# Products over 64 or 16 rows padded to all 128 rows, and two carried products a quarter in place of four

## The chip, the cores and the metric

One Trainium2 chip, all 8 cores, one sequence of 512 tokens on each core, no traffic between the cores. The metric is device time in microseconds (us) of the slowest core. The kernel before takes 182.59 us (median of 3 runs, 182.45 to 182.88).

## What is computed

Each core computes a Mamba-2 style mixer and a mixture-of-experts layer for its sequence, both with layer norms and residuals:

```python
x = x + layernorm(mixer(layernorm(x)))      # x: 512 x 256
x = x + layernorm(moe(layernorm(x)))
# mixer: z, xBC, dt = split(u @ W_in); xBC = silu(causal conv of 4 taps); x, B, C = split(xBC)
#   4 heads of 128, state of 64; the state-space scan over x*dt with B, C and A*dt
#   y = (scan + x*D) * silu(z), normalised by its mean square, times norm_w; y @ W_out
# moe: 16 experts of width 176, the 4 best a token, weighted by softmax; plus a shared expert of 704 times a sigmoid
```

## The kernel before, in words

**Numbers.** The large products are made of float32r pieces: each operand is split into a high part (ScalarE) and a low part (the rest, on VectorE or GpSimd), and TensorE adds high x high, high x low and low x high (`three`, L1084 to L1086; the same for the down products, L1377 to L1379). The products of the scan are plain float32; one such call is two MATMUL instructions in the trace.

**The scan.** The 512 tokens are taken in 4 quarters of 128. For quarter q, VectorE makes `xs` (x times dt, L766), `mix` (scores times decay, L775), `bw` (B times decay, L783) and `ce` (C times the decay since the quarter's start, L794). TensorE sums within the quarter (`scan_inside`, L1239), adds what the state carries in (`scan_carried`, which calls `carried`, L1224) and makes the next state (`next_state`, L1267). The state has 64 entries a head. Heads 0 and 1 lie in rows 0 to 63 of `state` and `ce`, heads 2 and 3 in rows 64 to 127, so each of the four carried products contracts 64 rows. Between the two lower and the two upper ones the code runs another piece of work (`meanwhile`) and waits for the semaphore `lower_rows_done`. VectorE then adds the skip path (L812), gates (`yg`, L821), and TensorE projects (`project_out`, L1284). Two tokens' quarters at a time get the norms (`x1`, L850), the powers of which GpSimd takes, and are turned for the next layer (`turn_x2`, L1301; its high part ScalarE L576, its low part `xt_lo` VectorE L882).

**The mixture of experts.** Chunks c = 0 to 5 hold the shared expert, 6 to 27 the routed ones, 128 hidden columns each. The order is the table `STEPS`: steps 0 to 5 are the shared chunks for the first 256 tokens, 6 to 11 for the last 256, step s = 12 and up is chunk s - 6 for all 512. TensorE runs `up(s)`, then `down(s - 2)`. Between them lies the loop ScalarE silu (L609, L607), VectorE product with the routing weights (L995) and with the up half (L998, `hidden`), ScalarE high part (L619), VectorE low part (L1011). In its own order ScalarE splits a coming chunk's weights (L558) after each L619, and GpSimd makes their low part (L401). SyncE loads the raw chunks (L318) and the routing weights spread over rows (L336). Steps 5 and 11 are chunk 5, which has only 64 hidden columns: `h_hi` holds high parts in rows 64 to 127 and low parts in rows 0 to 63, the raw weights are loaded twice, and `down` makes one product over all 128 rows (L1374) and one over the 64 upper rows (L1375), for each of two quarters. The first routed chunk's weights are spread by TensorE itself (`spread_first`, L1406 and L1407, 16 rows: one an expert). In step 9 ScalarE copies the turned routing weights to SBUF (`comb_t`, L634); SyncE then stores them to memory and reads them back spread, before it issues the load of chunk 9 (step 15).

Every engine's order is written out by hand; the semaphores are explicit.

Of the kernel before, what the change touches and what calls it, by code (L numbers as in the profile page):

```python
# [7 lines left out]
SEQ, D_MODEL = 512, 256  # L8
# [98 lines left out]
def sandwich_kernel(nc, x, w_in, w_out, small_d, gates_w, moe_w, ident_d, causal_d, later_d, index_d, out):  # L107
# [44 lines left out]
    with whole:  # L152
# [34 lines left out]
        bc_act = alloc("bc_act", [STATE, SEQ])  # L187
        c_act = alloc("c_act", [P, SEQ])
# [15 lines left out]
        ce = [alloc(f"ce{i}", [P, 2, P]) for i in range(2)]  # L204
# [25 lines left out]
        comb_hi = alloc("comb_hi", [EXPERTS, SEQ], F32R)  # L230
        comb_lo = alloc("comb_lo", [EXPERTS, SEQ], F32R)
        first_expert = alloc("first_expert", [EXPERTS, P], F32R)
# [65 lines left out]
        with nc.Block() as block:  # L298
# [53 lines left out]
            def _(pool):  # L352
# [4 lines left out]
                nc.gpsimd.memset(f32(first_expert[:]), 0.0)  # L357
                nc.gpsimd.memset(ones[:], 1.0).then_inc(sem("rows_zero"), 1)
                pool.wait_ge(sem("rows_zero"), 1)
                nc.gpsimd.memset(f32(first_expert[0:1, :]), 1.0)  # L360
# [3 lines left out]
                pool.wait_ge(sem("constants_set"), 1)  # L364

# [91 lines left out]
            def _(act):  # L457
# [60 lines left out]
                nc.scalar.activation(bc_act[0:STATE, :], conv[0:STATE, BC, :], ACT.Silu).then_inc(sem("silu_b_done"), 1)  # L518

                def silu_c(half):  # L520

                    nc.scalar.activation(c_act[half * STATE:(half + 1) * STATE, :], conv[STATE:P, BC, :], ACT.Silu).then_inc(sem("silu_c_done"), 1)
# [20 lines left out]
                nc.scalar.activation(b_tok[:], p_btok[:, 0:QS * STATE].rearrange("p (q n) -> p q n", q=QS), ACT.Copy).then_inc(sem("b_tok_done"), 1)  # L543
# [87 lines left out]
                def turn_comb():  # L631
                    act.wait_ge(sem("comb_turned"), 1)
                    nc.scalar.activation(comb_hi[:], p_comb[0:EXPERTS, :], ACT.Copy).then_inc(sem("comb_hi_done"), 1)
                    nc.scalar.activation(comb_t[:], p_comb[0:EXPERTS, :], ACT.Copy).then_inc(sem("comb_t_done"), 1)  # L634
# [38 lines left out]
            def _(dve):  # L673
# [111 lines left out]
                def decay_c(q):  # L785

                    dve.wait_ge(sem("cum_done"), q)
                    if q == 1:
                        dve.wait_ge(sem("silu_c_done"), 2)
                    if q >= 3:  # L790
                        dve.wait_ge(sem("y_filled"), q - 1)
                        dve.wait_ge(sem("state_done"), q - 1)
                    started = p_cum[:, 0:2 * P].rearrange("p (g l) -> p g l", g=2)
                    nc.vector.tensor_tensor(ce[q % 2][:], started, c_act[:, tokens(q)].unsqueeze(1).to_broadcast([P, 2, P]), ALU.mult).then_inc(sem("ce_done"), 1)  # L794
                    nc.vector.tensor_copy(carry[q % 2][:].unsqueeze(2), started[:, :, P - 1:P]).then_inc(sem("carry_done"), 1)
# [175 lines left out]
                def split_comb():  # L971
                    dve.wait_ge(sem("comb_hi_done"), 1)
                    nc.vector.tensor_tensor(comb_lo[:], p_comb[0:EXPERTS, :], f32(comb_hi[:]), ALU.subtract).then_inc(sem("comb_lo_done"), 1)
# [107 lines left out]
            def _(pe):  # L1081
# [111 lines left out]
                for h in range(HEADS):  # L1193
# [3 lines left out]
                    if h == 0:  # L1197

                        pe.wait_ge(sem("silu_b_done"), 1)
                        for q in range(QS):  # L1200
                            last = nc.tensor.transpose(p_btok[:, q * STATE:(q + 1) * STATE], bc_act[0:STATE, tokens(q)], ident[0:STATE, 0:STATE])
                        last.then_inc(sem("btok_filled"), 1)
                    if h == 1:

                        pe.wait_ge(sem("silu_c_done"), 1)
                        pe.wait_ge(sem("dt_y_done"), 1)
                        for q in range(QS):
                            last = nc.tensor.matmul(p_cb[:, tokens(q)], bc_act[0:STATE, tokens(q)], c_act[0:STATE, tokens(q)], start=True, stop=True)
                        last.then_inc(sem("cb_filled"), 1)
                        log_decay(0)  # L1210
# [11 lines left out]
                def carried(q, h):  # L1222
                    c = q % 2
                    return nc.tensor.matmul(p_y[c][:, h * P:(h + 1) * P], state[state_rows(h), h % 2, :], ce[c][state_rows(h), h % 2, :], start=False, stop=True, skip_group_check=True)  # L1224
# [21 lines left out]
                def scan_carried(q, meanwhile=None):  # L1246

                    pe.wait_ge(sem("ce_done"), q)
                    pe.wait_ge(sem("state_done"), q)
                    carried(q, 0)  # L1250
                    carried(q, 1).then_inc(sem("lower_rows_done"), 1)
                    if meanwhile:
                        meanwhile()
                    pe.wait_ge(sem("lower_rows_done"), q)
                    carried(q, 2)
                    carried(q, 3).then_inc(sem("y_filled"), 1)
# [55 lines left out]
                scan_carried(1, lambda: log_decay(2))  # L1312
# [9 lines left out]
                scan_carried(2, lambda: log_decay_from_start(3))  # L1322
# [38 lines left out]
                def down(s, qs):  # L1361
# [6 lines left out]
                    for q in qs:  # L1368
# [4 lines left out]
                        if is_half(s):  # L1373
                            nc.tensor.matmul(dst, h_hi[s % H_SLOTS][:, tokens(q)], w_hi[slot_of(c)][:, D_OFF:D_OFF + D_MODEL], start=False, stop=False, skip_group_check=True)  # L1374
                            last = nc.tensor.matmul(dst, hh[:, tokens(q)], lo, start=False, stop=True, skip_group_check=True)  # L1375
# [123 lines left out]
```

## Time and profile before

| | |
|---|---|
| median of 3 runs | 182.59 us |
| the profiled execution's own time | 182.94 us |
| its span, slowest core (core 4) | 181.2 us; all cores 180.1 to 181.2 |
| TensorE busy | 170.5 us, 94% of the span |
| TensorE's weight loads busy | 145.8 us, 80% |
| VectorE, ScalarE, GpSimd busy | 109.0, 90.8, 83.3 us |
| granted clock of TensorE, by core | 0.989 to 0.998 of full speed |
| DMA queues | 19.61 MB, 108 GB/s over the span |

The span runs from the first to the last instruction of a core. Matmuls overlap in the pipeline, so the record of one (0.39 us for 512 columns) is longer than the distance to the next (0.23 us), and what a product costs is read from start to start. A shape 128\*128 is rows contracted by rows put out.

### The profile page before, as it was taken

What the parts mean: (1) busy time and instruction counts of PE and PEld (TensorE: products, weight loads), DVE (VectorE), ACT (ScalarE), POOL (GpSimd) and SP (SyncE); (2) the same over time, 40 slices, a digit from 0 to 9 for tenths busy, and PEclk for the clock granted to TensorE, in tenths of its full rate; (3) what the DMA queues carried; (4) which work ended last, traced back from release to release, by engine and by line L of the source; (5) the groups of instructions that cost most, each with busy time, mean ns of one, the idle gap of its engine ahead of it and who ended that gap; (6) DMA issues with size and microseconds to landing.
All of it is one profiled execution on the core that took longest, in us unless ns stands there. A gap on an engine that the chain in (4) does not pass through costs nothing.

```text
span 181.2 us, 2886 instructions; the slowest of 8 cores (180.1 to 181.2 us)
## 1 busy us (share of the span) xinstructions
PE 170.5 (94%) x1021; PEld 145.8 (80%) x1021; DVE 109.0 (60%) x247; ACT 90.8 (50%) x161; POOL 83.3 (46%) x77
## 2 busy tenths in 40 slices
PE   5899998998999999999999999999999999999970
PEld 4577677896789988988788888888888888888860
DVE  0569997678758469656357754554444554554473
ACT  3375999663733644583256454444444444443321
POOL 3295599746668400174255644444444444440011
PEclk9999999999999999999999999999999999999998
DMA  5880800002333310014758699677676797430003
GB/s 137 176 233 19 220 25 0 2 0 87 101 51 87 113 64 0 5 40 118 260 142 183 187 162 173 166 197 211 148 159 161 157 127 107 131 66 0 0 0 116
DMA packets 11215, 19.61 MB, mean 108 GB/s; under 512 B 1840, under 2 KB 4784, under 8 KB 11200
## 3 DMA queue, kind: packets, MB, share of 16 engines
q1 hardware_dynamic: 10768, 19.27, 44.9%
q10 hardware_dynamic: 432, 0.15, 0.4%
q8 instruction: 8, 0.13, 0.3%
q14 instruction: 7, 0.06, 0.1%
HBM read 18.86 MB, written 0.56 MB: 107 GB/s over the span
## 4 chain that ended last, share of the span: by engine, by line
PE 79%; DVE 6%; DMA 5%; ACT 3%; issue 2%; SPq 1%; POOLq 1%; DVEq 0%; POOL 0%
PE bank L1084 16%; PE bank L1086 15%; PE bank L1085 15%; PE bank L1377 6%; PE bank L1379 6%; PE bank L1378 6%; DMA win_raw<-in_W_in 5%; PE bank L1284 4%; PE bank L1224 2%; DVE conv L726 1%; PE bank L1239 1%; DVE win_hi L706 1%; PE bank L1267 1%; PE bank L1166 1%; PE bank L1219 1%
## 5 line engine op out<-in xcount | busy, mean ns | idle before, releaser
L401 POOL TENSOR_TENSOR w_lo<-win_raw,w_hi 128x768 fp32r<-128x768 f32 x15 | 27.7, 1848 | 35.6 <-ACT w_hi L558 35.0
L619 ACT ACTIVATE seg_hi<-bank 128x512 fp32r<-128x512 f32 (+2 forms) x34 | 17.8, 523 | 43.0 <-DVE bank L998 43.0
L401 POOL TENSOR_TENSOR win_lo<-win_raw,win_hi 128x768 fp32r<-128x768 f32 (+1 forms) x13 | 23.4, 1804 | 25.3 <-ACT win_hi L558 24.7
L1011 DVE TENSOR_TENSOR seg_lo<-bank,seg_hi 128x512 fp32r<-128x512 f32 (+1 forms) x32 | 19.4, 607 | 16.8 <-ACT seg_hi L619 16.5
L995 DVE TENSOR_TENSOR weighted<-bank,spread 128x512 f32<-128x512 f32 x22 | 15.2, 692 | 23.1 <-ACT bank L609 23.0
L1084 PE MATMUL bank<-xt_hi,win_hi 128*128 128x512 f32 (+1 forms) x76 | 28.1, 370 | 0.0
L1086 PE MATMUL bank<-xt_hi,win_lo 128*128 128x512 f32 (+1 forms) x76 | 27.8, 366 | 0.0
L1085 PE MATMUL bank<-xt_lo,win_hi 128*128 128x512 f32 (+1 forms) x76 | 27.6, 363 | 0.0
L1084 PE MATMUL bank<-xt_hi,w_hi 128*128 128x512 f32 (+1 forms) x72 | 26.2, 365 | 0.4 <-DVE xt_lo L882 0.4
L1085 PE MATMUL bank<-xt_lo,w_hi 128*128 128x512 f32 (+1 forms) x72 | 25.7, 357 | 0.0
L1086 PE MATMUL bank<-xt_hi,w_lo 128*128 128x512 f32 (+1 forms) x72 | 25.7, 357 | 0.0
L998 DVE TENSOR_TENSOR bank<-weighted,bank 128x512 f32<-128x512 f32 (+2 forms) x34 | 20.4, 601 | 6.1 <-ACT weighted L607 3.0
L609 ACT ACTIVATE bank<-bank 128x512 f32<-128x512 f32 x22 | 12.8, 584 | 12.1 <-PE bank L1086 12.1
L1377 PE MATMUL bank<-w_hi,seg_hi 128*128 128x256 f32 x60 | 17.0, 284 | 0.0
L1379 PE MATMUL bank<-w_hi,seg_lo 128*128 128x256 f32 x60 | 16.9, 281 | 0.0
L1378 PE MATMUL bank<-w_lo,seg_hi 128*128 128x256 f32 x60 | 16.8, 280 | 0.0
L1086 PEld LDWEIGHTS bank<-xt_hi,win_lo 128*128 128x128 f32 x76 | 14.3, 188 | 2.6
L1085 PEld LDWEIGHTS bank<-xt_lo,win_hi 128*128 128x128 f32 x76 | 14.3, 188 | 2.0
L1084 PEld LDWEIGHTS bank<-xt_hi,win_hi 128*128 128x128 f32 x76 | 14.3, 188 | 2.0
L1084 PEld LDWEIGHTS bank<-xt_hi,w_hi 128*128 128x128 f32 x72 | 13.6, 188 | 2.8 <-issue 0.9
L1086 PEld LDWEIGHTS bank<-xt_hi,w_lo 128*128 128x128 f32 x72 | 13.6, 188 | 2.1
L1085 PEld LDWEIGHTS bank<-xt_lo,w_hi 128*128 128x128 f32 x72 | 13.5, 188 | 1.6
(198 smaller groups left out, 345.9 us busy)
## 6 DMA issues: line engine op xcount, KB each, us to landing
win_raw<-in_moe SPq DMA_DIRECT2D x27, 384.0 KB, 4.4
spread<-comb_scratch SPq DMA_DIRECT2D x7, 256.0 KB, 7.7
spread<-comb_scratch SPq DMA_DIRECT2D x4, 224.0 KB, 4.4
spread<-comb_scratch SPq DMA_DIRECT2D x4, 192.0 KB, 6.3
spread<-comb_scratch SPq DMA_DIRECT2D x4, 160.0 KB, 5.1
x_in<-in_x SPq DMA_DIRECT2D x2, 256.0 KB, 4.3
win_raw<-in_W_in SPq DMA_DIRECT2D x2, 256.0 KB, 7.6
win_raw<-in_W_in SPq DMA_DIRECT2D x1, 512.0 KB, 8.9
```

The source lines that it names most:

```text
L401: nc.gpsimd.tensor_tensor(w_lo[slot_of(c)][:, w_cols(c)], raw[c % RAW_SLOTS][:, w_cols(c)], f32(w_hi[slot_of(c)][:, w_cols(c)]), ALU.subtr ...
L609: nc.scalar.activation(p_g[b][:], p_g[b][:], ACT.Silu).then_inc(sem("silu_g_done"), 1)
L619: nc.scalar.activation(h_hi[s % H_SLOTS][rows, cols], hidden_bank(s)[rows, cols], ACT.Copy).then_inc(sem("h_hi_done"), 1)
L995: nc.vector.tensor_tensor(weighted[b][:], p_g[b][:], spread[r % SPREAD_SLOTS][:], ALU.mult).then_inc(sem("weighted_done"), 1)
L998: nc.vector.tensor_tensor(hidden_bank(s)[rows, cols], weighted[b][rows, cols], hidden_bank(s)[rows, cols], ALU.mult).then_inc(sem("hidden_ ...
L1011: nc.vector.tensor_tensor(dst, hidden_bank(s)[rows, cols], f32(h_hi[s % H_SLOTS][rows, cols]), ALU.subtract).then_inc(sem("h_lo_done"), 1)
L1084: nc.tensor.matmul(dst, lh, rh, start=start, stop=False)
L1085: nc.tensor.matmul(dst, lh, rl, start=False, stop=False)
L1086: return nc.tensor.matmul(dst, ll, rh, start=False, stop=stop)
L1377: nc.tensor.matmul(dst, hh[:, tokens(q)], hi, start=(s == (0, EARLY)[q // PAIR] and q % PAIR == 0), stop=False, skip_group_check=True)
L1378: nc.tensor.matmul(dst, hh[:, tokens(q)], lo, start=False, stop=False, skip_group_check=True)
L1379: last = nc.tensor.matmul(dst, hl[:, tokens(q)], hi, start=False, stop=(s in (EARLY - 1, FIRST_ROUTED - 1, len(STEPS) - 1)), skip_group_ch ...
```

## The change

`c_act`, `ce`, `comb_hi`, `comb_lo` and `first_expert` get 128 rows, and `c_act` and `ce` twice the columns, with zeros where a product must add nothing. GpSimd sets these zeros once at the start. `c_act[:, 0]` holds C in the lower 64 rows and zeros above, `c_act[:, 1]` the reverse. So `ce` for a group g is block-diagonal: one product of `state[:, g, :]` with its 256 columns gives heads g and g + 2. Nothing is put between the carried products any more. The turning of B, the scores `p_cb`, the half steps' second product and the spreading of the first chunk's weights contract 128 rows too. `bc_act` now has silu of B and C together.

```diff
-        bc_act = alloc("bc_act", [STATE, SEQ])
-        c_act = alloc("c_act", [P, SEQ])
+        bc_act = alloc("bc_act", [P, SEQ])
+        c_act = alloc("c_act", [P, 2, SEQ])
-        ce = [alloc(f"ce{i}", [P, 2, P]) for i in range(2)]
+        ce = [alloc(f"ce{i}", [P, 2, 2, P]) for i in range(2)]
-        comb_hi = alloc("comb_hi", [EXPERTS, SEQ], F32R)
-        comb_lo = alloc("comb_lo", [EXPERTS, SEQ], F32R)
-        first_expert = alloc("first_expert", [EXPERTS, P], F32R)
+        comb_hi = alloc("comb_hi", [P, SEQ], F32R)
+        comb_lo = alloc("comb_lo", [P, SEQ], F32R)
+        first_expert = alloc("first_expert", [P, P], F32R)
...
-                nc.gpsimd.memset(f32(first_expert[:]), 0.0)
                 nc.gpsimd.memset(ones[:], 1.0).then_inc(sem("rows_zero"), 1)
                 pool.wait_ge(sem("rows_zero"), 1)
-                nc.gpsimd.memset(f32(first_expert[0:1, :]), 1.0)
...
                 pool.wait_ge(sem("constants_set"), 1)
+                nc.gpsimd.memset(c_act[:], 0.0)
+                nc.gpsimd.memset(f32(comb_hi[:]), 0.0)
+                nc.gpsimd.memset(f32(comb_lo[:]), 0.0)
+                nc.gpsimd.memset(f32(first_expert[:]), 0.0).then_inc(sem("pads_set"), 1)
+                pool.wait_ge(sem("pads_set"), 1)
+                nc.gpsimd.memset(f32(first_expert[0:1, :]), 1.0)
...
-                nc.scalar.activation(bc_act[0:STATE, :], conv[0:STATE, BC, :], ACT.Silu).then_inc(sem("silu_b_done"), 1)
+                nc.scalar.activation(bc_act[:], conv[:, BC, :], ACT.Silu).then_inc(sem("silu_b_done"), 1)
...
-                    nc.vector.tensor_tensor(ce[q % 2][:], started, c_act[:, tokens(q)].unsqueeze(1).to_broadcast([P, 2, P]), ALU.mult).then_inc(sem("ce_done"), 1)
+                    nc.vector.tensor_tensor(ce[q % 2][:], started.unsqueeze(2).to_broadcast([P, 2, 2, P]), c_act[:, :, tokens(q)].unsqueeze(1).to_broadcast([P, 2, 2, P]), ALU.mult).then_inc(sem("ce_done"), 1)
...
-                            last = nc.tensor.matmul(p_cb[:, tokens(q)], bc_act[0:STATE, tokens(q)], c_act[0:STATE, tokens(q)], start=True, stop=True)
+                            last = nc.tensor.matmul(p_cb[:, tokens(q)], bc_act[:, tokens(q)], c_act[:, 0, tokens(q)], start=True, stop=True)
...
-                def carried(q, h):
+                def carried(q, g):
                     c = q % 2
-                    return nc.tensor.matmul(p_y[c][:, h * P:(h + 1) * P], state[state_rows(h), h % 2, :], ce[c][state_rows(h), h % 2, :], start=False, stop=True, skip_group_check=True)
+                    pair = p_y[c][:].rearrange("p (j g l) -> p g j l", j=2, g=2)[:, g]
+                    return nc.tensor.matmul(pair, state[:, g, :], ce[c][:, g], start=False, stop=True, skip_group_check=True)
...
                     carried(q, 0)
-                    carried(q, 1).then_inc(sem("lower_rows_done"), 1)
-                    if meanwhile:
-                        meanwhile()
-                    pe.wait_ge(sem("lower_rows_done"), q)
-                    carried(q, 2)
-                    carried(q, 3).then_inc(sem("y_filled"), 1)
+                    carried(q, 1).then_inc(sem("y_filled"), 1)
...
-                scan_carried(1, lambda: log_decay(2))
+                scan_carried(1)
+                log_decay(2)
...
-                scan_carried(2, lambda: log_decay_from_start(3))
+                scan_carried(2)
+                log_decay_from_start(3)
...
-                            last = nc.tensor.matmul(dst, hh[:, tokens(q)], lo, start=False, stop=True, skip_group_check=True)
+                            last = nc.tensor.matmul(dst, h_hi[s % H_SLOTS][:, tokens(q)], w_lo[slot_of(c)][:, D_OFF:D_OFF + D_MODEL], start=False, stop=True, skip_group_check=True)
```

TensorE's order in the scan around quarter 1 before: `bank<-ce,state` are the carried products, `bank<-seg_hi,later_r` and the row after it `log_decay(2)`, `bank<-w_o,yg` the projection of quarters 0 and 1.

```order
L1239 MATMUL bank<-mix,xs 128x128 x4
L1224 MATMUL bank<-ce,state 128x128 x2
L1166 MATMUL bank<-seg_hi,later_r 128x512
L1167 MATMUL bank<-seg_lo,later_r 128x512
L1224 MATMUL bank<-ce,state 128x128 x2
L1284 MATMUL bank<-w_o,yg 128x256 x8
```

The same place now:

```order
L1245 MATMUL bank<-mix,xs 128x128 x4
L1230 MATMUL bank<-ce,state 128x2x128 x2
L1170 MATMUL bank<-seg_hi,later_r 128x512
L1171 MATMUL bank<-seg_lo,later_r 128x512
L1285 MATMUL bank<-w_o,yg 128x256 x8
```

Four products of 128 columns have become two of 256, all of them ahead of `log_decay(2)`; quarter 2 moves in the same way ahead of `log_decay_from_start(3)`.

GpSimd's order at the start before, up to the first power of the first layer norm (`rs<-ve,power`); TensorE's first product waits for the last `rows_r`:

```order
L353 MEMSET seg_hi 128x512
L355 MEMSET rows_r 128x128 x2
L356 MEMSET power 128x4
L357 MEMSET first_expert 16x128
L358 MEMSET ones 128x1
L360 MEMSET first_expert 1x128
L362 MEMSET rows_r 128x64 x2
L374 ISA
L374 TENSOR_TENSOR rs<-ve,power 128x2 x2
```

The same place now:

```order
L353 MEMSET seg_hi 128x512
L355 MEMSET rows_r 128x128 x2
L356 MEMSET power 128x4
L357 MEMSET ones 128x1
L360 MEMSET rows_r 128x64 x2
L363 MEMSET c_act 128x1024
L364 MEMSET comb_hi 128x512
L365 MEMSET comb_lo 128x512
L366 MEMSET first_expert 128x128
L368 MEMSET first_expert 1x128
L378 ISA
L378 TENSOR_TENSOR rs<-ve,power 128x2 x2
```

The two small memsets of `first_expert` have left the stretch before the last `rows_r`, and five memsets stand between it and the power.

## Rows read from the trace of the kernel before

**Rows 1.** TensorE's waits: waiting group, releaser, us in total, times, longest.

```profile
PE bank L1166 <- DVE x L850: 0.5, 1, 0.5
PE bank L1239 <- issue: 0.5, 1, 0.5
PE bank L1084 <- DVE xt_lo L882: 0.4, 1, 0.4
```

**Rows 2.** Timeline of TensorE, quarter 1: start us, us, engine line op.

```profile
32.88 0.71 PE L1224 MATMUL bank<-ce,state 64*128 64x128 f32 x4
33.52 0.50 PE L1166 MATMUL bank<-seg_hi,later_r 128*128 128x512 f32 x1
...
34.19 0.71 PE L1224 MATMUL bank<-ce,state 64*128 64x128 f32 x4
34.83 3.72 PE L1284 MATMUL bank<-w_o,yg 128*128 128x256 f32 x16
38.20 0.47 PE L1177 MATMUL bank<-seg_hi,rows_r 128*128 128x256 f32 x1
```

**Rows 3.** Timeline of VectorE at `ce` of quarter 2.

```profile
40.53 0.42 DVE L794 TENSOR_TENSOR ce<-bank,c_act 128x256 f32<-128x256 f32 x1
```

**Rows 4.** VectorE's group of `mix`: busy us, mean ns, idle before it.

```profile
L775 DVE TENSOR_TENSOR mix<-bank,cb 128x512 f32<-128x512 f32 x4 | 2.7, 686 | 0.6 <-ACT bank L510 0.6
```

**Rows 5.** Timelines of ScalarE and TensorE before the second layer starts.

```profile
44.18 0.60 ACT L572 ACTIVATE xn<-x,shift,rs 128x256 f32<-128x256 f32 x1 [0.91 <-DVE shift L875]
...
45.13 0.66 PE L1301 MATMUL bank<-ident,xn 128*128 128x128 f32 x4
```

**Rows 6.** Timelines of TensorE and VectorE, quarter 3 and its projection.

```profile
48.88 1.47 PE L1224 MATMUL bank<-ce,state 64*128 64x128 f32 x8
50.28 3.81 PE L1284 MATMUL bank<-w_o,yg 128*128 128x256 f32 x16
...
51.29 0.69 DVE L821 TENSOR_TENSOR yg<-bank,gate_z 128x512 f32<-128x512 f32 x1
```

**Rows 7.** Timeline of TensorE, the half step's down products.

```profile
86.34 0.28 PE L1374 MATMUL bank<-win_hi,seg_hi 128*128 128x256 f32 x1
86.55 0.38 PE L1375 MATMUL bank<-win_lo,seg_hi 64*128 64x256 f32 x1
86.86 0.39 PE L1374 MATMUL bank<-win_hi,seg_hi 128*128 128x256 f32 x1
...
87.83 0.39 PE L1085 MATMUL bank<-xt_lo,w_hi 128*128 128x512 f32 x1
88.06 0.39 PE L1086 MATMUL bank<-xt_hi,w_lo 128*128 128x512 f32 x1
```

**Rows 8.** Timelines of VectorE and TensorE where the first routing weights are spread.

```profile
78.14 0.67 DVE L973 TENSOR_TENSOR comb_lo<-bank,comb_hi 16x512 fp32r<-16x512 f32 x1
...
78.97 0.28 PE L1379 MATMUL bank<-win_hi,seg_lo 128*128 128x256 f32 x1
79.18 0.49 PE L1406 MATMUL bank<-comb_hi,first_expert 16*128 16x512 f32 x1
...
80.17 0.39 PE L1085 MATMUL bank<-xt_lo,w_hi 128*128 128x512 f32 x1
```

**Rows 9.** Timelines of ScalarE, GpSimd, TensorE: chunk 9, core 4.

```profile
88.38 0.85 ACT L558 ACTIVATE win_hi<-win_raw 128x768 fp32r<-128x768 f32 x1 [3.86 <-DMA win_raw<-in_moe]
...
89.30 1.85 POOL L401 TENSOR_TENSOR win_lo<-win_raw,win_hi 128x768 fp32r<-128x768 f32 x1 [5.54 <-ACT win_hi L558]
...
91.81 0.40 PE L1084 MATMUL bank<-xt_hi,win_hi 128*128 128x512 f32 x1
```

**Rows 10.** Timeline of ScalarE at the same split on core 2.

```profile
86.13 0.84 ACT L558 ACTIVATE win_hi<-win_raw 128x768 fp32r<-128x768 f32 x1 [2.49 <-DMA win_raw<-in_moe]
```

**Rows 11.** Timeline of GpSimd at the start.

```profile
0.74 0.53 POOL L353 MEMSET seg_hi<- 128x512 f32 x1 [0.29 <-POOLq L1490]
...
6.55 0.70 POOL L374 TENSOR_TENSOR rs<-ve,power 128x2 f32<-128x2 f32 x1 [4.37 <-DVE ve L686]
```

**Rows 12.** A stretch of the routed steps: length, busy us and count of PE, PEld, ...

```profile
110.00:173.00 63.00, 62.93 (x363) 54.88 (x361) 31.20 (x45) 26.54 (x42) 23.66 (x13) 1.00 0.59 125
```

More of the change, by code:

```diff
@@ L517, in _ @@
                 act.wait_ge(sem(f"conv_done{BC}"), 1)
-                nc.scalar.activation(bc_act[0:STATE, :], conv[0:STATE, BC, :], ACT.Silu).then_inc(sem("silu_b_done"), 1)
+                nc.scalar.activation(bc_act[:], conv[:, BC, :], ACT.Silu).then_inc(sem("silu_b_done"), 1)
                 def silu_c(half):
-                    nc.scalar.activation(c_act[half * STATE:(half + 1) * STATE, :], conv[STATE:P, BC, :], ACT.Silu).then_inc(sem("silu_c_done"), 1)
+                    nc.scalar.activation(c_act[half * STATE:(half + 1) * STATE, half, :], conv[STATE:P, BC, :], ACT.Silu).then_inc(sem("silu_c_done"), 1)
                 conv_start(4, 3)
@@ L542, in _ @@
                 act.wait_ge(sem("btok_filled"), 1)
-                nc.scalar.activation(b_tok[:], p_btok[:, 0:QS * STATE].rearrange("p (q n) -> p q n", q=QS), ACT.Copy).then_inc(sem("b_tok_done"), 1)
+                nc.scalar.activation(b_tok[:], p_btok[:].rearrange("p (q n) -> p q n", q=QS)[:, :, 0:STATE], ACT.Copy).then_inc(sem("b_tok_done"), 1)
                 silu_c(1)
@@ L632, in turn_comb @@
                     act.wait_ge(sem("comb_turned"), 1)
-                    nc.scalar.activation(comb_hi[:], p_comb[0:EXPERTS, :], ACT.Copy).then_inc(sem("comb_hi_done"), 1)
+                    nc.scalar.activation(comb_hi[0:EXPERTS, :], p_comb[0:EXPERTS, :], ACT.Copy).then_inc(sem("comb_hi_done"), 1)
                     nc.scalar.activation(comb_t[:], p_comb[0:EXPERTS, :], ACT.Copy).then_inc(sem("comb_t_done"), 1)
@@ L972, in split_comb @@
                     dve.wait_ge(sem("comb_hi_done"), 1)
-                    nc.vector.tensor_tensor(comb_lo[:], p_comb[0:EXPERTS, :], f32(comb_hi[:]), ALU.subtract).then_inc(sem("comb_lo_done"), 1)
+                    nc.vector.tensor_tensor(comb_lo[0:EXPERTS, :], p_comb[0:EXPERTS, :], f32(comb_hi[0:EXPERTS, :]), ALU.subtract).then_inc(sem("comb_lo_done"), 1)
                 def gate_shared(i):
@@ L1200, in _ @@
                         for q in range(QS):
-                            last = nc.tensor.transpose(p_btok[:, q * STATE:(q + 1) * STATE], bc_act[0:STATE, tokens(q)], ident[0:STATE, 0:STATE])
+                            last = nc.tensor.transpose(p_btok[:, tokens(q)], bc_act[:, tokens(q)], ident[:])
                         last.then_inc(sem("btok_filled"), 1)
@@ L1244, in scan_inside, with scan_carried @@
                         last.then_inc(sem("y_filled"), 1)
-                def scan_carried(q, meanwhile=None):
+                def scan_carried(q):
                     pe.wait_ge(sem("ce_done"), q)
```

## The prediction

> **What bounds the kernel now.** I read TensorE's waits first, then its timeline stage by stage, then for each place where it comes near to waiting the timelines of the engines that release it. TensorE is the bound: in the routed steps it is busy 62.93 of 63.00 us [rows 12], and its listed waits after the start are few. Three matter here [rows 1]: in the scan, 0.5 us before L1239 (the first decayed scores come from ScalarE and VectorE), 0.5 us before L1166 (for x1 of VectorE), 0.4 us before L1084 (for the low part of the turned activations). So in the scan the end is set by turns by TensorE and by a chain on VectorE, and afterwards by TensorE alone. A saving on TensorE counts only as far as nothing else becomes the last to arrive, so the slack at each meeting point decides.
>
> **What a product over 64 rows costs.** In the half step [rows 7] a product of 256 columns over 64 rows starts 0.21 us after the full one before it, the next full one 0.31 us later, and from the first L1374 (86.34) to L1085 (87.83) five steps take 1.49 us. Between two full products of 512 columns lie 0.23 us (87.83 to 88.06), so I take 0.12 for 256. All full, the five would take 4 x 0.12 + 0.23 = 0.71. Each change between a product over 64 rows and a full one thus costs about 0.2 us, the exposed weight load included. I take the excess as a cost of the changes. The other bound is that none of it goes (a rival below).
>
> **The parts of the change.**
>
> *Start.* GpSimd now sets 1024 + 512 + 512 + 128 columns on 128 rows and one small row. By the memset of 512 columns (0.53) that is under 2.4 us with 0.2 for the single row, and GpSimd stands idle 4.37 us before the first power [rows 11]: hidden, with 2 us to spare; without that cover each us over would delay the layer norm by as much. TensorE's warm-up starts two short memsets earlier and ends in a wait for the norm anyway: 0. What the turning of B and the scores save over 128 rows comes ahead of the first L1239, which waits 0.5 us for scores that ScalarE and VectorE deliver [rows 1]: 0 as well, since the saving only lengthens that wait.
>
> *Carried products, quarter 1.* Before: from 32.88 to 34.83, 1.95 us, with two full products in between [rows 2]. Now: four instructions of 256 columns. The nearest rows are L1284's, 16 instructions of this shape and type from 34.83 to 38.20, 0.21 each, so 0.84; then the two of `log_decay(2)`, 2 x 0.23, and 0.11 by which the first one's record (0.50) is longer than that of an L1085 in a stream (0.39) [rows 2, 7], since its weight load shows after products of another kind: 1.41. Saved 0.54. Low bound nothing (they keep their 0.16 an instruction of 128 columns), high bound 0.65 if that 0.11 goes too.
> At this place a rule speaks against the change. The rows show the eight old instructions of quarter 3 one after another, 1.40 us, 0.17 each [rows 6], with no overlap of the two halves. The Trainium skill ("TensorE: Matmul & The Clock Gate", section "Why this matters for your kernels") says that products over few rows in different row groups run side by side, and to slice them for it. By that rule the old quarter would cost about half of its rows, some 0.7, and the padded 0.84 would lose 0.14 a quarter; by the rows it gains. The trace does not agree with it here: the code holds the halves apart with a semaphore, and two products of one half follow each other.
>
> *`ce` is twice as wide.* It took 0.42 for 256 columns [rows 3]; the nearest operation of 512 columns out of PSUM with a spread operand takes 0.686 [rows 4]. So +0.27 on VectorE in each of quarters 1 to 3 (bounds 0 and 0.42). In quarter 1 TensorE does not wait at L1224 nor at the projection (neither is among its waits), and the longer VectorE work behind `ce` meets them with time to spare: it costs nothing there.
>
> *Quarter 2.* The projection ends 0.54 earlier, and statistics and state with it, but `ce` stands ahead of x1 on VectorE [rows 3]: x1, and L1166 which waits for it, come only 0.54 - 0.27 = 0.27 earlier. Then TensorE saves another 0.6 in the carried products (same pattern), which puts it ahead of its next supplier: the normalised rows `xn` of ScalarE end at 44.78, TensorE began to turn them at 45.13 [rows 5]. They come 0.27 earlier, at 44.51, so the turning starts then, up to 0.6 earlier (I take 0.57), and with it xt_lo and the first L1084 of the second layer.
>
> *Quarter 3.* `ce` adds 0.27 again ahead of the gating: VectorE is 0.57 - 0.27 = 0.30 early, while TensorE's eight instructions (48.88 to 50.28) become four of 0.84 and it is over 1 us early. The projection of quarter 3 waits for yg, which ends at 51.98 [rows 6]: it starts 0.30 earlier. **Gain out of the scan: 0.30 us**, for about 1.7 us taken off TensorE there. What is late next is VectorE.
>
> *First half step.* Five changes go, about 0.76 us. But the spreading follows: TensorE's last L1379 before it starts at 78.97, L1406 at 79.18, and `comb_lo`, which L1406 needs, ends at 78.81 [rows 8]. That copy hangs on a stretch in which VectorE goes from one routing operation to the next, so it does not come earlier than the scan's gain. TensorE, 0.76 earlier, stands 0.5 us waiting for it. From about 78.85 on, L1406, L1407, L1084 come at full rows: 0.10 for the first load (L1406's record of 0.49 against 0.39) and 3 x 0.23 to L1085, which starts at 79.64 in place of 80.17. Gain here some 0.52 in all (bounds 0.3, if the 16 rows cost nothing extra, and 0.6).
>
> *Second half step.* 1.49 - 0.71 = 0.78. Together 1.30 behind the scan's 0.30.
>
> *Where it stops.* Step 15 needs chunk 9. ScalarE waits 3.86 us for its load and splits it at 88.38, GpSimd finishes the low part at 89.30 + 1.85 = 91.15, and TensorE starts it at 91.81 [rows 9]: a slack of 0.66, of which I count 0.6. The load is issued after the routing weights have gone to memory and come back, and these hang on the same VectorE stretch. So it lands 0.30 earlier and no more, and of the 1.30 only 0.6 gets through; TensorE waits some 0.7 us before step 15. From there on the others have the time to get ahead: in the steps after it TensorE is the one that never rests [rows 12], so nothing else binds to the end.
>
> **The sum.** 0.30 + 0.60 = 0.90 us of some 3.5 us that go from TensorE's own time. The profiled execution took 182.94 (span 181.2 and 1.74 around it), so 182.04 for its like; the median of the runs stands 0.35 lower: 182.59 - 0.90 = 181.69, say **181.7**.
>
> **The rivals.**
> 1. *The load of chunk 9 does not bind.* The slowest core is the one whose load lands last: on core 2 the split began at 86.13, on core 4 at 88.38 [rows 9, 10]. That spread is traffic, and the next execution may have less of it. Then the whole 0.30 + 1.30 = 1.60 counts: 181.0. For it: core 2 shows how much sooner it can land. Against: the slowest one counts.
> 2. *VectorE takes back the scan's gain.* If the padded carried products save nothing and `ce` costs its 0.27 on the chains of quarters 2 and 3, the scan loses 0.54; the half steps still give 0.60: 182.5. Half of that: 182.1. Against it: L1284's 0.21 is the same shape.
> 3. *The excess is not the 64 rows'.* Then the change does not do what it says: no gain in the half steps either, and 0.54 lost: 183.1, **slower**. The point of decision is whether padded L1375 starts 0.12 or still 0.21 to 0.31 after its neighbour. For it: products over 128 rows of another kind show part of such a gap too, as L1177 after L1284, whose record is 0.47 long where L1374's of the same 256 columns is 0.28 [rows 2, 7]. Against: the excess appears at each change of rows and never between two full products of a kind.
> 4. *Chunk 9 lands later.* If it lands d us later, the gain is 0.90 - d; slower by over 0.2% needs d over 1.3. Chunks 10 and 11 could be issued closer behind it and share the queues; the two cores shown are 2.25 apart, so d of 0.5 is possible and 1.3 unlikely. 0.5 gives 182.2.
>
> **Chances.** Forecast 0.50 (its own range 181.3 to 182.1, by the load's landing), rival 1 0.20, rival 2 0.13, rival 3 0.07, rival 4 0.10. A measurement of this kernel tells about 0.2% from no change, 0.37 us: faster is below 182.22, slower above 182.96. Faster: 0.50 + 0.20, half of rival 2 and two thirds of 4: 0.84. Slower: most of rival 3 and a little of 4: 0.06. Same: 0.10. The range reaches from rival 1 to rival 2, 180.9 to 182.4, and leaves out rival 3 and the ends.
>
> **What would show it.** In the new profile the padded L1375 and its neighbours 0.12 us apart; four carried instructions 0.21 apart; `ce` at 0.69; VectorE's yg of quarter 3 ending about 0.3 earlier (relative to L1239 of quarter 0), TensorE idle before the projection of quarter 3; TensorE idle about 0.5 before the spreading and up to 0.7 before step 15, with the low part of chunk 9 ending just before; nothing after that. Wrong would be: no idle time before step 15 with 1.6 us gained, 64-row gaps that remain at 128 rows, or a memset that ends after the first power was due.

## The result, and the profile after

The changed kernel takes 181.24 us (median of 4 runs, 181.07 to 181.62), the kernel before 182.55 in the same comparison: ratio 0.9925, 95% interval 0.9904 to 0.9946. That is 1.3 us less, between 1.0 and 1.8. A second comparison on another chip gave 0.9926 (0.991 to 0.9942). The forecast was 181.7, with a range of 180.9 to 182.4.

TensorE's waits in the new profile (core 3; waiting group, releaser, us in total, times, longest), against [rows 1]:

```profile
PE bank L1170 <- DVE x L854: 0.8, 1, 0.8
PE bank L1285 <- DVE yg L825: 0.6, 1, 0.6
...
PE bank L1245 <- issue: 0.6, 1, 0.6
PE bank L1302 <- DVE xs L770: 0.6, 1, 0.6
...
PE bank L1088 <- DVE bank L1002: 0.4, 1, 0.4
PE bank L1088 <- DVE xt_lo L886: 0.4, 1, 0.4
PE bank L1409 <- DVE comb_lo L977: 0.3, 1, 0.3
```

These rows show where TensorE's saved time went. The two waits that it had in the scan besides the first, before `log_decay(3)` (L1170, was L1166, 0.5) and before the second layer (0.4), have become 0.8 and 0.4. Four are new: before the projection of quarter 3 (L1285), before the turning of the normalised rows (L1302), before the spreading (L1409), and before step 15 (the L1088 that waits for L1002, `hidden(13)`).

The scan on TensorE, against [rows 2, 6]:

```profile
32.02 1.03 PE L1230 MATMUL bank<-ce,state 128*128 128x256 f32 x4
32.70 0.58 PE L1170 MATMUL bank<-seg_hi,later_r 128*128 128x512 f32 x1
33.11 0.40 PE L1171 MATMUL bank<-seg_lo,later_r 128*128 128x512 f32 x1
33.35 3.62 PE L1285 MATMUL bank<-w_o,yg 128*128 128x256 f32 x16
...
40.62 0.47 PE L1170 MATMUL bank<-seg_hi,later_r 128*128 128x512 f32 x1 [0.78 <-DVE x L854]
...
43.80 0.66 PE L1302 MATMUL bank<-ident,xn 128*128 128x128 f32 x4 [0.55 <-DVE xs L770]
...
48.55 1.89 PE L1285 MATMUL bank<-w_o,yg 128*128 128x256 f32 x8
51.06 1.96 PE L1285 MATMUL bank<-w_o,yg 128*128 128x256 f32 x8 [0.62 <-DVE yg L825]
```

From the first carried product to the projection of quarter 1 it is 33.35 - 32.02 = 1.33 us, where it was 1.95. The four carried instructions together have a record of 1.03 us; one alone has 0.38 (the middle value of L1230), so they start (1.03 - 0.38) / 3 = 0.22 apart, as those of L1285 do. The projection of quarter 3 begins as one block and stands for 0.6 us in its middle.

VectorE's wider product of quarter 2, `xs` of quarter 3, and its gating of quarter 3:

```profile
38.95 0.68 DVE L798 TENSOR_TENSOR ce<-bank,c_act 128x512 f32<-128x512 f32 x1
...
43.06 0.68 DVE L770 TENSOR_TENSOR xs<-bank,dt 128x512 f32<-128x512 f32 x1
...
50.23 0.69 DVE L825 TENSOR_TENSOR yg<-bank,gate_z 128x512 f32<-128x512 f32 x1
```

0.68 in place of 0.42 [rows 3]. `xs` ends at 43.74, and TensorE begins to turn the normalised rows at 43.80: the code has `turn_x2(0)` wait for `xs_done` of quarter 3. yg ends at 50.92, just before the second half of the projection starts.

The second half step on TensorE, against [rows 7]:

```profile
84.65 0.28 PE L1377 MATMUL bank<-win_hi,seg_hi 128*128 128x256 f32 x1
84.77 0.28 PE L1378 MATMUL bank<-win_lo,seg_hi 128*128 128x256 f32 x1
84.89 0.28 PE L1377 MATMUL bank<-win_hi,seg_hi 128*128 128x256 f32 x1
85.00 0.28 PE L1378 MATMUL bank<-win_lo,seg_hi 128*128 128x256 f32 x1
85.13 0.39 PE L1088 MATMUL bank<-xt_hi,w_hi 128*128 128x512 f32 x1
85.36 0.39 PE L1089 MATMUL bank<-xt_lo,w_hi 128*128 128x512 f32 x1
```

84.65 to 85.36 is 0.71 us, where it was 1.49. Every product of 256 columns is followed 0.12 later by the next.

The spreading on VectorE and TensorE, against [rows 8]:

```profile
76.91 0.67 DVE L977 TENSOR_TENSOR comb_lo<-bank,comb_hi 16x512 fp32r<-16x512 f32 x1
...
77.10 0.28 PE L1382 MATMUL bank<-win_hi,seg_lo 128*128 128x256 f32 x1
77.73 0.47 PE L1409 MATMUL bank<-comb_hi,first_expert 128*128 128x512 f32 x1 [0.35 <-DVE comb_lo L977]
78.03 0.39 PE L1410 MATMUL bank<-comb_lo,first_expert 128*128 128x512 f32 x1
78.26 0.39 PE L1088 MATMUL bank<-xt_hi,w_hi 128*128 128x512 f32 x1
78.49 0.39 PE L1089 MATMUL bank<-xt_lo,w_hi 128*128 128x512 f32 x1
```

`comb_lo` ends at 77.58, TensorE has been done with the down product since 77.22, and L1409 starts at 77.73.

Chunk 9 on ScalarE, GpSimd and TensorE, with VectorE's product `hidden(13)`, against [rows 9]:

```profile
87.03 0.85 ACT L562 ACTIVATE win_hi<-win_raw 128x768 fp32r<-128x768 f32 x1 [3.89 <-DMA win_raw<-in_moe]
...
87.96 1.84 POOL L405 TENSOR_TENSOR win_lo<-win_raw,win_hi 128x768 fp32r<-128x768 f32 x1 [5.58 <-ACT win_hi L562]
...
89.13 0.70 DVE L1002 TENSOR_TENSOR bank<-weighted,bank 128x512 f32<-128x512 f32 x1
...
89.24 0.28 PE L1382 MATMUL bank<-w_hi,seg_lo 128*128 128x256 f32 x1
89.97 0.47 PE L1088 MATMUL bank<-xt_hi,win_hi 128*128 128x512 f32 x1 [0.45 <-DVE bank L1002]
```

The low part ends at 89.80 and `hidden(13)` at 89.83, and TensorE, which waits for both, starts step 15 at 89.97, 0.73 behind the last product where 0.12 would do: 0.61 lost. ScalarE splits chunk 9 and only then takes the silu that `hidden(13)` needs, so while it waits for the load (3.89 us here) both are late; on every core, before and after, the two end within 0.04 us of each other, `hidden(13)` never the earlier. The other cores' timelines show 0.58, 0.64 and 0.61 lost on cores 1, 5 and 7, 0.15 on core 4, and 0.03 or less on cores 0, 2 and 6.

Since each core starts at another moment, all kernels are compared from here on by distances on each core's own TensorE timeline, as medians over the cores: from the first decayed-score product (the first L1239) to the first product of step 1 after the scan (**scan**), from there to the second instruction of step 12 (**middle**, with the first half step and the spreading), and from there to the first product of step 15 (**last**, with the second half step). From there to the end of the last product the median is 83.5 to 83.6 us in every kernel of the table, so nothing behind step 15 takes a gain back.

| kernel | scan | middle | last | lost before step 15, by core | us against before, by ratio |
|---|---|---|---|---|---|
| before | 24.54 | 25.88 | 11.63 | none | |
| changed | 24.25 | 25.29 | 11.26 | 0 to 0.64 | -1.4 |
| changed, once more (after_again) | 24.25 | 25.29 | 11.00 | 0 to 0.63 | -1.3 |
| half_only | 24.54 | 25.48 | 10.91 | 0 to 0.54 | -1.0 |
| scan_only | 24.26 | 25.89 | 11.63 | none | -0.4 |
| load9_first | 24.26 | 25.29 | 10.88 | none | -1.8 |
| gate_first | 23.51 | 25.29 | 10.95 | 0 to 0.52 | -2.2 |
| gate_first_load9 | 23.52 | 25.31 | 10.89 | none | -2.6 |
| ce_narrow | 23.72 | 25.30 | 10.89 | 0 to 0.98 | one run |
| ce_late (cores 4 to 7) | 23.06 | 25.30 | 10.89 | none | -2.6 |
| both_again (cores 4 to 7) | 23.51 | 25.30 | 10.89 | none | -2.2 |
| grouped | 24.54 | 25.51 | 11.24 | 0 to 0.15 | one run |
| spread_only (cores 4 to 7) | 24.54 | 25.52 | 11.65 | none | one run |

In the profiled executions of ce_late, both_again and spread_only, all on one chip, cores 0 to 3 had a lower granted clock (0.965 to 0.98, the others 0.989 and up), and the kernel before took 183.25 there, so their distances are taken from cores 4 to 7 and their times are compared only with each other. The last column is (1 - ratio) x 182.5.

### The profile page after: what moved, and what is told of

Its sections match the earlier page's. It is cut to its first block, busy times and chain, and to the rows that moved or that the text cites. A ratio compares the mean times of both kernels' runs of the same rounds, so it can differ in the third digit from the quotient of the medians.

```text
span 179.3 us, 2864 instructions; the slowest of 8 cores (178.6 to 179.3 us)
## 1 busy us (share of the span) xinstructions
PE 166.5 (93%) x1009; PEld 144.6 (81%) x1009; DVE 108.8 (61%) x247; ACT 90.3 (50%) x161; POOL 85.3 (48%) x80
## 4 chain that ended last, share of the span: by engine, by line
PE 61%; DVE 11%; DMA 10%; issue 5%; ACT 5%; SPq 3%; POOL 2%; DVEq 1%; POOLq 1%; ACTq 0%
PE bank L1088 12%; PE bank L1090 12%; PE bank L1089 12%; PE bank L1380 6%; PE bank L1381 5%; PE bank L1382 5%; DMA win_raw<-in_W_in 5%; DMA win_raw<-in_moe 4%; PE bank L1285 3%; DVE bank L1002 2%; SPq L336 1%; DVE conv L730 1%; DVE seg_lo L1015 1%; PE bank L1245 1%; ACT seg_hi L623 1%
## 5 line engine op out<-in xcount | busy, mean ns | idle before, releaser
L1088 PE MATMUL bank<-xt_hi,win_hi 128*128 128x512 f32 (+1 forms) x76 | 28.2, 371 | 0.4 <-DVE bank L1002 0.4
L1088 PE MATMUL bank<-xt_hi,w_hi 128*128 128x512 f32 (+1 forms) x72 | 25.9, 360 | 0.4 <-DVE xt_lo L886 0.4
L1002 DVE TENSOR_TENSOR bank<-weighted,bank 128x512 f32<-128x512 f32 (+2 forms) x34 | 20.4, 601 | 5.9 <-ACT weighted L611 2.8
L1088 PEld LDWEIGHTS bank<-xt_hi,win_hi 128*128 128x128 f32 x76 | 14.3, 188 | 3.0 <-POOL win_lo L405 0.6
L1088 PEld LDWEIGHTS bank<-xt_hi,w_hi 128*128 128x128 f32 x72 | 13.6, 188 | 2.2 <-issue 0.5
```

What stands on the lines that cost most here:

```text
L1002: nc.vector.tensor_tensor(hidden_bank(s)[rows, cols], weighted[b][rows, cols], hidden_bank(s)[rows, cols], ALU.mult).then_inc(sem("hidden_ ...
L1088: nc.tensor.matmul(dst, lh, rh, start=start, stop=False)
```

## The experiments

**One part at a time.** half_only is the kernel before with one line changed:

```diff
-                            last = nc.tensor.matmul(dst, hh[:, tokens(q)], lo, start=False, stop=True, skip_group_check=True)
+                            last = nc.tensor.matmul(dst, h_hi[s % H_SLOTS][:, tokens(q)], w_lo[slot_of(c)][:, D_OFF:D_OFF + D_MODEL], start=False, stop=True, skip_group_check=True)
```

> The kernel before with the half steps' second down product over all 128 rows, nothing else. Theory (a change between 64 rows and 128 costs about 0.2 us, chunk 9 caps what gets through): from the first down product of a half step to the second instruction of the next step 0.71 us in place of 1.49, twice; at the first one only about 0.3 us gets past the low part of the routing weights, at the second all 0.78; on the cores with the latest chunk 9 a wait of up to 0.4 us before step 15. 0.7 to 1.1 us faster than before. Rival (half of the gain seen came from the start, by chance or by the memsets): the two half steps alone give under 0.5 us. Rival (the scan made most of it): the same.

Ratio 0.9943 (0.9929 to 0.9957), so 1.0 us, 181.28 against 182.34. The middle is 0.40 shorter, the last stretch 0.72, the scan not at all. Two half steps are most of what the change gives. The wait before step 15 is there on four cores (0.54, 0.35, 0.27, 0.08).

scan_only is the other piece: the changed kernel, in which the turning of B, the scores, the half steps and the spreading are as before.

```diff
-                            last = nc.tensor.matmul(dst, h_hi[s % H_SLOTS][:, tokens(q)], w_lo[slot_of(c)][:, D_OFF:D_OFF + D_MODEL], start=False, stop=True, skip_group_check=True)
+                            last = nc.tensor.matmul(dst, hh[:, tokens(q)], lo, start=False, stop=True, skip_group_check=True)
...
-        comb_hi = alloc("comb_hi", [P, SEQ], F32R)
+        comb_hi = alloc("comb_hi", [EXPERTS, SEQ], F32R)
...
-        bc_act = alloc("bc_act", [P, SEQ])
+        bc_act = alloc("bc_act", [STATE, SEQ])
...
```

> The changed kernel with only the scan's part kept (block-diagonal C, two carried products a quarter); turning of B, scores, spreading and half steps are as before. Theory: VectorE's wider product takes back half of what TensorE saves; from the first decayed-score product to the first product of step 1 24.25 us in place of 24.54, so 0.3 us faster than before, no wait before step 15, half steps at 1.49. Rival (the scan is worth its whole 1.7 us of TensorE time): 1 us or more. Rival (the wider product eats all): no change.

Ratio 0.9976 (0.9967 to 0.9986): 0.25 to 0.6 us. The scan is 0.28 shorter and nothing else moved. So the scan gives about 0.3 us, neither nothing nor the 1.7 us that it takes off TensorE.

spread_only pads only the operands of the two spreading products.

```diff
-        first_expert = alloc("first_expert", [EXPERTS, P], F32R)
+        first_expert = alloc("first_expert", [P, P], F32R)
...
```

> The kernel before with the spreading of the first routing weights over 128 rows, nothing else. Theory (the cost is in the change of rows, at 16 as at 64): from the last down product before it to the second instruction of step 12 0.82 to 0.9 us in place of 1.20; 0.3 to 0.4 us faster in the stretch, 181.9 to 182.1 in all. Rival (16 rows cost nothing extra, and only the half steps pay): 1.20 as before.

Its timeline of TensorE, on core 6:

```profile
78.03 0.28 PE L1382 MATMUL bank<-win_hi,seg_lo 128*128 128x256 f32 x1
78.15 0.39 PE L1409 MATMUL bank<-comb_hi,first_expert 128*128 128x512 f32 x1
78.38 0.39 PE L1410 MATMUL bank<-comb_lo,first_expert 128*128 128x512 f32 x1
...
78.85 0.39 PE L1088 MATMUL bank<-xt_lo,w_hi 128*128 128x512 f32 x1
```

0.82 us where 1.20 was: 16 rows cost at their two changes 0.38, what 64 cost. The time expected (181.9 to 182.1) did not come: the one run took 183.21, on the chip where the kernel before takes 183.25, so only the stretch speaks here.

**Is it the change of rows, or the 64 rows?** grouped is the kernel before, with the half step's products over 128 rows of both quarters first and then the two over 64.

```diff
-                            last = nc.tensor.matmul(dst, hh[:, tokens(q)], lo, start=False, stop=True, skip_group_check=True)
+                            if q % PAIR == PAIR - 1:
+                                for p in (q - 1, q):
+                                    last = nc.tensor.matmul(shared_cols(p), hh[:, tokens(p)], lo, start=False, stop=True, skip_group_check=True)
```

> The kernel before with the half step's four products in another order: both over 128 rows first, then both over 64. Theory (the cost is in the change of rows): two changes in place of four, so from the first of the four to the second instruction of the next step about 1.1 us in place of 1.49, and the two products over 64 rows start 0.12 apart. Rival (a product over 64 rows is slow by itself): 1.49 as before, and the second 64-row product starts 0.2 to 0.3 after the first. Total within 0.5 us of before.

Timeline of TensorE (the products over 64 rows are on L1377 here):

```profile
85.40 0.40 PE L1374 MATMUL bank<-win_hi,seg_hi 128*128 128x256 f32 x2
85.73 0.50 PE L1377 MATMUL bank<-win_lo,seg_hi 64*128 64x256 f32 x2
86.16 0.50 PE L1084 MATMUL bank<-xt_hi,w_hi 128*128 128x512 f32 x1
86.50 0.39 PE L1085 MATMUL bank<-xt_lo,w_hi 128*128 128x512 f32 x1
```

From 85.40 to 86.50 is 1.10 us: the same four products, still two over 64 rows, but two changes in place of four, and half of the 0.78 is gone. The rival, that a product over 64 rows is slow by itself, would have left 1.49 and is out.

One part of the expectation missed: the two over 64 rows do not stand 0.12 apart. All records of L1377 (shortest, median and longest in ns, two half steps):

```profile
L1377 PE MATMUL bank<-win_lo,seg_hi x4: 276/330/386, 69.2 to 86.0; 64*128 64x256 f32 x4
```

The first behind a change has a record of 0.38, the second only 0.28, and the two together take 0.50, so the second starts 0.50 - 0.28 = 0.22 behind the first. The cost of a change thus falls in two places: 0.09 ahead of the first product of another row count (0.21 from L1374 to L1375 in [rows 7], where full products stand 0.12 apart), and 0.10 to 0.11 between that product and its successor (0.22 here; 0.34 from L1084 to L1085 behind the last change, where a stream has 0.23). The second part is no sign of slow 64-row products, since the full L1084 pays it too. The weight loads show the second part:

```profile
86.16 0.19 PEld L1084 LDWEIGHTS bank<-xt_hi,w_hi 128*128 128x128 f32 x1
86.27 0.19 PEld L1085 LDWEIGHTS bank<-xt_lo,w_hi 128*128 128x128 f32 x1
86.50 0.19 PEld L1086 LDWEIGHTS bank<-xt_hi,w_lo 128*128 128x128 f32 x1
```

L1086's load starts with the product before it (L1085, 86.50), but L1084's load, the first behind the change, starts only with its own product (86.16).

A rule of the Trainium skill ("TensorEngine Tiling (Array Packing)", section "Key Properties") says that changing the tiling mode drains the engine, and going from tile to tile within a mode does not. The trace agrees with the first half, at 0.2 us a change; no run here shows the second, as a semaphore lies between the products over the lower and the upper rows.

The one run took 181.65 against 182.34, 0.7 less, where a total within 0.5 of before was expected; both half steps shortened, the middle by 0.37 and the last stretch by 0.39.

**The cap at step 15.** load9_first is the changed kernel with SyncE's order altered:

```diff
+                load_raw(W_SLOTS + RAW_SLOTS)
                 for r in range(1, SPREAD_SLOTS):
                     load_spread(r)
...
-                    if W_SLOTS + RAW_SLOTS + r < CHUNKS:
+                    if r and W_SLOTS + RAW_SLOTS + r < CHUNKS:
```

> The changed kernel, with the load of chunk 9 issued before the four loads of spread routing weights in place of after them. Theory (four cores wait 0.6 us for chunk 9 before step 15): chunk 9 lands 1.5 us or more earlier, that wait is gone on every core, and the slowest core is 0.3 to 0.6 us faster than the changed kernel: 1.6 to 1.9 us below before. Rival (the wait hangs on the ScalarE and VectorE loop or on the spread weights, not on the load): the wait stays or grows, no gain over the changed kernel.

Ratio 0.9903 (0.9889 to 0.9917), 1.8 us below before. The wait is gone on every core, and the last stretch is 10.85 to 10.89 on all of them. The low part of chunk 9 ends 56.9 us after the first decayed-score product, where it was 60.9 on the latest core of the changed kernel, so the load was what the wait hung on, for `hidden(13)` too: with the load early it ends 1.8 us ahead of step 15. The spread weights, which now come behind it, hold nobody up.

**The cap in the scan.** gate_first moves one VectorE operation of the changed kernel:

```diff
                 hidden(0)
-                hidden_low(0)
                 skip_path(3)
                 gate(3)
+                hidden_low(0)
```

> The changed kernel, with VectorE's skip path and gating of quarter 3 ahead of the low part of step 0 in place of behind it. Theory (the scan's saving on TensorE is held back by VectorE at yg of quarter 3, where TensorE waits 0.6 us): that wait goes, 0.5 to 0.75 us more gets out of the scan (about 23.6 us from the first decayed-score product to the first product of step 1, in place of 24.25), and the load of chunk 9 comes earlier with it: 180.5 to 180.8. Rival (TensorE's saving in the scan is lost elsewhere, in the norm's chain): no gain.

Ratio 0.988 (0.9866 to 0.9895), 2.2 us below before. The scan is 23.51, 0.74 shorter, and the wait for yg is no longer among TensorE's. It was VectorE's way to yg of quarter 3 that held that much of the scan's saving back.

ce_narrow leaves out part of the computation, what the state carries into heads 2 and 3, and makes only half of the block-diagonal C; GpSimd sets the other half to zero at the start:

```diff
+                for i in range(2):
+                    nc.gpsimd.memset(ce[i][:, :, 1, :], 0.0)
...
-                    nc.vector.tensor_tensor(ce[q % 2][:], started.unsqueeze(2).to_broadcast([P, 2, 2, P]), c_act[:, :, tokens(q)].unsqueeze(1).to_broadcast([P, 2, 2, P]), ALU.mult).then_inc(sem("ce_done"), 1)
+                    nc.vector.tensor_tensor(ce[q % 2][:, :, 0, :], started, c_act[:, 0:1, tokens(q)].to_broadcast([P, 2, P]), ALU.mult).then_inc(sem("ce_done"), 1)
```

> The changed kernel with only the first half of the block-diagonal C made in each quarter, 256 columns as before the change; what the state carries into heads 2 and 3 is left out (its half of the buffer stays zero). Theory (the wider product costs 0.27 us on VectorE's chain, in quarters 2 and 3): from the first decayed-score product to the first product of step 1 23.7 us in place of 24.25, 0.5 us, and L1170's wait for x1 is 0.3 shorter. Rival (VectorE's width is hidden): 24.25 as in the changed kernel.

The scan is 23.72, 0.53 shorter, twice 0.27, as expected. The wait for x1 (core 0) is 0.3 shorter, that for yg is still there:

```profile
PE bank L1287 <- DVE yg L827: 0.6, 1, 0.6
...
PE bank L1172 <- DVE x L856: 0.5, 1, 0.5
```

**A version that beats both.** gate_first_load9 has both moves.

> Both moves: gating ahead of the low part, and chunk 9's load ahead of the spread loads. Theory (both caps lifted, they add up): about 0.6 us from the one and 0.6 from the other over the changed kernel: 179.9 to 180.1, no wait before step 15. Rival (one cap hides behind the other): as the better of the two alone, about 180.5.

Ratio 0.9859 (0.9842 to 0.9877), 179.88 us against 182.35. It is below gate_first (180.14) and load9_first, though the difference from gate_first is within both intervals; in the stretches the two gains add up exactly, 23.52 and 10.89. both_again is the same kernel.

> Gating ahead of the low part and chunk 9's load first, once more, to stand beside ce_late on one chip: 179.8 to 180.0.

180.99 against 183.25, ratio 0.9881 (0.986 to 0.9902). The 179.8 to 180.0 expected did not come on this chip, on which the kernel before is slower too.

ce_late goes one step on, in VectorE's order and in TensorE's:

```diff
-                decay_c(2)
                 residual(0)
                 residual_stats(0)
                 norm_stats(0)
+                decay_c(2)
...
+                turn_x2(0)
                 next_state(2)
-                turn_x2(0)
```

> Both moves as above, and in the scan: VectorE makes C's block-diagonal product of quarter 2 behind the norm's statistics (while GpSimd takes the power) in place of ahead of x1, and TensorE turns the normalised rows ahead of the next state. Theory (what still holds back the scan is VectorE's chain through x1 and xn, 0.6 us of TensorE's wait before the turning): the wait for x1 shrinks to 0.2, the turning starts 0.5 earlier, and 0.4 to 0.6 us more gets out: 179.3 to 179.5. Rival (the carried products, now waiting for the late product, lose what x1 gains): 179.9, with a new wait of 0.6 before them.

Its waits on core 5:

```profile
PE bank L1231 <- DVE ce L799: 1.2, 1, 1.2
...
PE bank L1171 <- DVE x L855: 0.2, 1, 0.2
```

The wait for x1 is down to 0.2, but the carried products of quarter 2 now wait 1.2 us, and still the scan is 23.06 in place of 23.51: counted from the first decayed-score product, the normalised rows come 0.45 earlier than in both_again and the turning 0.4. The two moves were not made one at a time, so which of them the gain needs is not shown. In time 180.68 against 180.99, ratios 0.9858 (0.9837 to 0.988) and 0.9881: the stretch says 0.45 us, the times alone do not settle it.

## Why the prediction was right, and where it was off

Every step is compared by the distances above, before against changed.

- **Half steps at 0.71**: predicted, measured 0.71 in the second.
- **The cost is in the change of rows, 0.2 us each**: predicted; grouped and spread_only show it.
- **Start worth nothing**: the memsets end at 4.2 us and the first power starts at 5.12, because VectorE's `ve` comes then; the slack was 0.9 to 1.6 us by core, not the 2 forecast, since the input landed earlier than in the profile before. The first decayed-score product waits 0.6 us in place of 0.5 [rows 1]. The two profiled executions differ there by 0.45 us (median of the cores), which is chance: half_only and grouped, with the start of before, begin the scan as early (28.8 and 29.1, the changed kernel 29.0, before 29.5).
- **Carried products at 0.21 an instruction, `ce` +0.27**: measured 0.22 and 0.26. The group came to 1.33 where 1.41 was forecast, because the 0.11 for a weight load behind products of another kind was not there.
- **The gain of quarter 1, 0.54**: mis-sized. VectorE's `ce` of quarter 2 comes 0.82 us earlier on every core, counted from the first decayed-score product. The 0.54 was missing the 0.08 of the line above, and it was taken from the start of L1224 to the start of L1284, which leaves out what the changes cost outside these two: 0.09 ahead of the first and 0.10 behind the second. All four changes at 0.2 give the 0.8.
- **Quarter 2, x1 and the rows 0.27 earlier, the turning 0.57**: the second came for another reason than the one given. x1 and the normalised rows come 0.55 earlier (0.82 less the wider `ce`), twice the forecast. But the slack of 0.35 between `xn` (44.78) and the turning (45.13) [rows 5] did not exist, since the turning waits for `xs` of quarter 3 as well, and that ended at 45.08:

```profile
44.39 0.69 DVE L766 TENSOR_TENSOR xs<-bank,dt 128x512 f32<-128x512 f32 x1
```

The turning could therefore come only as much earlier as VectorE did, 0.55. That this is close to the 0.57 is luck: a gain put 0.28 too low, and 0.30 counted for a slack that was not there.
- **Gain out of the scan 0.30**: measured 0.29, and the place where it stops is the one named, yg of quarter 3. The last step, 0.57 less 0.27 for the next `ce`, is right (0.55 less 0.26), but it stands on the two errors above.
- **Middle 0.52**: measured 0.59. The step that was off is that the low part of the routing weights comes no earlier than the scan's gain. Counted from step 1 it started at 23.85 us before (78.14 - 54.29 on core 4) and 23.68 after (76.91 - 53.23 on core 3). In the kernel before, ScalarE's copy that it hangs on had waited for TensorE too, which the earlier TensorE resolved. Of these 0.17 some 0.1 went again, as L1409 starts 0.15 behind `comb_lo` where 0.04 was forecast. The five changes counted for the first half step are four.
- **The cap at step 15**: predicted 0.6 of the 0.78 plus 0.52, a wait of 0.7. Measured a loss of 0.58 to 0.64 on four cores, so these gain 0.97 to 1.06 us up to step 15, counted from the scan's start, and were forecast at 0.90. The other four lose 0 to 0.15 there and gain 1.45 to 1.67. The load is what it hangs on, as said, but by way of `hidden(13)` as much as of the low part, which the prediction did not name.
- **The size**: 0.90 forecast, 1.3 measured, inside the range, and the chance for "faster" was right. The term that was mis-sized is the cap, 0.60: I took core 4 of the one profile, which was both the latest to start and the latest to get chunk 9, for the slowest core of every run. In the new profile the three latest to start (cores 1, 2 and 5) lose 0.58, 0.03 and 0.64 there. The rest of the difference could also be nothing: the lower end of the ratio's interval is 1.0 us. Why the load lands at another time on each core stays open.

Of the rivals, the first (the load does not bind) holds on half of the cores, and load9_first shows what it is worth. The second (VectorE takes back the scan's gain) has its price right, 0.53 in ce_narrow, but TensorE's saving was larger than it. The third is refuted by grouped and by the 0.71 of the padded half steps. The fourth did not come.

The rule weighed in the prediction, that products over few rows in different row groups run side by side, was not tried: the code keeps the two halves, which write to one PSUM bank, apart with a semaphore, and no run takes that wait away.

## What to carry to other kernels

Where TensorE is the bound, read its start-to-start distances at every product whose row count differs from its neighbours': here each change cost 0.2 us. Padding with zeros took the changes away at no cost in TensorE's streaming time (but 0.26 us of VectorE a quarter for the wider `ce`), and grouping such products halved their number. The cost lies on both sides of a change, so a window must reach one product further than the products that change.

A saving on the bounding engine has to be followed to each place where that engine meets another, with the slack read there; of the 3.5 us that the forecast took off TensorE 1.3 arrived, and two moves in other engines' orders (VectorE's gating, SyncE's load) brought another 1.2.

A product can wait for more than one supplier. `xs` beside `xn` left no slack where 0.35 was read, and `hidden(13)` ended with the low part of chunk 9: read every semaphore ahead of the product in the code before a slack is taken.

Where the end depends on a load that lands at another time on every core, take the slack from several cores, not from the slowest one alone.

## What the runs showed of the hardware that was not expected

A change of row count costs TensorE 0.09 us ahead of the first product behind it and 0.10 to 0.11 between that product and its successor, at 16 rows (0.38 for two changes in spread_only) as at 64 (0.39 for two in grouped).

A first product behind a wait costs its successor a part of that too, with no change of rows: L1410 follows L1409 by 0.30 after the wait for `comb_lo` in the changed kernel, where both have 128 rows, and by 0.23 in spread_only, where nothing is waited for (78.15 to 78.38).

Going from float32 to float32r products over 128 rows cost nothing, though the starts look otherwise. L1170 is recorded at 32.70, 0.03 behind the start of the last carried instruction, and L1171 only 0.41 behind L1170. From the first carried instruction to L1171 it is 33.11 - 32.02 = 1.09 us, and four at 0.216 (L1285's distance, (3.62 - 0.38) / 15) and one at 0.23 are 1.09. A distance from the last product of one kind to the first of another is therefore not to be read alone: it would have given 0.17 for each carried instruction.
